# A three-layer decoder on 8 cores: inverse roots as logarithm and exponential on ScalarE, weight conversions spread, one residual moved ahead

## Chip, cores and metric

The kernel runs on all 8 cores of one Trainium2 chip (two dies of four cores). Every core takes 128 of the 1024 rows of the output, without talking to the others. The metric is the device time of the slowest core in microseconds (us); the three runs of the kernel before have a median of 201.97 us.

## What is computed

The reference, cut to what matters (B = 2 sequences of 512 rows, 128 channels):

```python
x = x + attn(layernorm(x), Wq, Wk, Wv, Wo)            # 16 heads of 64, 4 key heads, rotary, ALiBi
x = x + xattn(layernorm(x), context, mask, ...)       # 8 heads of 64, 32 context rows
x = x + ffn(layernorm(x), ...)
#   ffn: x = x + msa(layernorm(x) * w1 + b1)          16 heads of 8 channels
#        x = x + moe(layernorm(x) * w2 + b2)          8 experts, the one with the largest gate is taken, hidden 512, gelu
# layernorm(x) = (x - mean) / sqrt(var + 1e-5)
```

Layer norms therefore follow each other: one before the attention, one before the cross attention, two in a row before the inner attention (written as one with the variance scaled: 1 / sqrt(var * (1 + eps) + eps * eps)), and one before the experts. Each needs one inverse root of a variance for each row.

## The kernel before, in words

Work is laid out by hand, engine by engine, with semaphores between them. Each core holds its sequence's 512 rows as four tiles of 128 and computes keys and values for all of them; queries of the last stages are needed for its own tile alone.

- **Start.** VectorE (DVE in the profile) takes the moments of the rows (L878, L881), adds eps (L883), GpSimd (POOL) raises it to the power -0.5 (L1360), DVE scales the rows (L886), TensorE (PE) turns them (L658), and the first projections follow (L540). ScalarE (ACT) meanwhile splits weights into a high and a low part (L1174, L1191, L1192). DVE copies the position rows (L893, L928), and the SP queue moves them into place (L417).
- **Attention.** `attention_plan` (L101 to L170) writes one list, `PLAN`, of entries such as `("st", head, tile)`; every engine walks the same list and issues its own part of each entry, in that order. Heads are taken in 8 pairs. "sq" is a score product whose row maximum DVE takes (L565, L964), "st" the score product that ACT exponentiates (L597, L598, L1253), "sum" POOL's sum of probabilities (L1395), "pv" the product with the values (L605), "den" the denominators (L620), "denout" and "rc" their logarithm and exponential on ACT (L1268, L1276), "norm" the scaling on DVE (L971, L975), "wo" the output projection (L629; L638 for the last pair, in two halves) and "res" the residual addition (L982; L989 for the last pair).
- **Between the attention and the inner attention.** Each engine has a list of `cross(kind, f)` steps for the two halves f of the rows: moments and residual (DVE L989, L867, L870, L1004), inverse root (POOL L1415), scaling (L1008), turning (PE L680, ACT L1290), scores, softmax (ACT L1294), turning (PE L700, ACT L1298), product (L709), residual (L1029), moments of the double layer norm (L1036, L1037), inverse roots (POOL L1427, and L1428 for the core's own rows), scaling (L1042), turning (L719, ACT L1302). ACT converts the experts' second weights (four pieces of 128 x 1024) at L1284, between its last attention step and its first cross step; POOL takes their low parts at L1433.
- **Inner attention.** `INNER` orders "keys", "max", "rows", "score", "out" (PE L729, L739, L746, L756, L764); DVE takes maxima (L1068), ACT the exponentials (L1335).
- **Experts.** After the inner attention: turning (L797), denominators (L1085, L1086), turning (L801), projection (L804), residual and moments (L1089 to L1092), inverse root on POOL (L1435), scaling (L1094), gate and experts (L810 to L856). ACT loads the table of gelu at L1338, right after it has copied the inner attention's output (L1337).
- **Keeping TensorE awake.** `keep_warm(times, bank)` issues that many 128 x 128 products of ones into a bank that nobody reads (L648); it stands where PE waits.

The end of `PLAN` and of two engines' lists, as they stand before:

```python
put(H, 0, *[("pv", p + 1, t) for t in range(QT)], ("den", p + 1), ("wo", p), ("wo", p + 1, 0), ("wo", p + 1, 1))
put(H, 1, ("denout", p + 1, 0), ("rc", p + 1, 0), ("denout", p + 1, 1), ("rc", p + 1, 1),
    ("norm", p + 1, 0), ("norm", p + 1, 1), ("res", p), ("res", p + 1, 0))
# PE, cross("tr", 0):
for signal, value in ((a_lastres, 1), (a_lastres, 2), (s_stat, 2), (s_stat, 3)):
    keep_warm(12, STB[0])
    pe.wait_ge(signal, value)
```

## Time and profile before

| | us |
|---|---|
| median of 3 runs (201.94 to 202.22) | 201.97 |
| the profiled execution, its own time | 201.83 |
| its span on the slowest core, core 0 | 200.0 |
| spans of the eight cores | 196.7 to 200.0 |
| PE busy on core 0 | 183.6 (92%) |
| DVE, ACT, POOL busy | 130.5, 114.3, 105.9 |

The profile is of one execution. Its span runs from the first to the last instruction of a core; the device time has 1.83 us around it. The engines' busy times are sums over stages that have different limits. The "granted clock" is the share of 2.4 GHz that TensorE was allowed: 1.00 is 2.4 GHz, 0.50 is 1.2 GHz. In the rows of a timeline, the first number is the start in us from the span's start, the second the busy time of the row's instructions in us, and the bracket is the idle time of that engine before the row and what ended it.

### The profile page before, as it was taken

Reading aid. Unit: us, or ns where it says so; the run is one execution under the profiler, and the core shown is the slowest. Engines: PE = TensorE matmul, PEld = TensorE weight load, DVE = VectorE, ACT = ScalarE, POOL = GpSimd, SP = SyncE. Lnnn points to the kernel's source line nnn. Section 1 sums busy time; section 2 is a strip of 40 time slices with the busy share of each in tenths; the row PEclk is TensorE's granted clock in tenths of the full one; section 3 lists DMA queues with packets and bytes.
Section 4 is the critical chain, followed back from the end, with each engine's and each line's share of the span. In section 5 each row is a group of like instructions: output and inputs, shape, how many; then the busy total and the mean of one; then the engine's idle time right before and its main releaser. Section 6 shows DMA issues by size and latency. Waiting matters only on the chain. (4 is left out here: it accounts for less than half of the span.)

```text
span 200.0 us, 3283 instructions; the slowest of 8 cores (196.7 to 200.0 us)
## 1 busy us (share of the span) xinstructions
PE 183.6 (92%) x1184; PEld 122.2 (61%) x1184; DVE 130.5 (65%) x237; ACT 114.3 (57%) x208; POOL 105.9 (53%) x90
## 2 busy tenths in 40 slices
PE   7988689999999899999999999988999699988994
PEld 7856467745554655657466455375986256567974
DVE  1698859786988876949747431275866867216744
ACT  2399496796988566685546455292316547760030
POOL 7314757759675797676977574837021980003000
PEclk9999999999999999999999999999999969999999
DMA  4995063734233865673773000000000000000000
GB/s 75 269 249 132 2 157 70 192 68 98 54 117 108 193 155 141 176 185 100 186 123 105 1 3 3 0 2 0 3 0 3 0 0 0 3 0 3 0 0 13
DMA packets 10955, 14.95 MB, mean 75 GB/s; under 512 B 4187, under 2 KB 5467, under 8 KB 10908
## 3 DMA queue, kind: packets, MB, share of 16 engines
q1 hardware_dynamic: 10940, 14.75, 30.5%
q8 instruction: 9, 0.15, 0.3%
q14 instruction: 6, 0.05, 0.1%
HBM read 8.36 MB, written 0.07 MB: 42 GB/s over the span
## 5 line engine op out<-in xcount | busy, mean ns | idle before, releaser
L964 DVE TENSOR_REDUCE mneg<-bank 128x1 fp32r<-128x512 f32 x64 | 43.2, 686 | 20.3 <-PE bank L565 19.4
L1253 ACT ACTIVATE probs<-bank 128x512 f32<-128x512 f32 x64 | 37.9, 599 | 23.8 <-PE bank L598 23.1
L1395 POOL TENSOR_TENSOR psums<-psums,probs 128x512 f32<-128x512 f32 x32 | 45.2, 1413 | 8.7 <-ACT probs L1253 7.0
L565 PE MATMUL bank<-khaux,qaux 96*128 96x512 f32 x64 | 28.2, 448 | 5.0 <-DVE mneg L964 2.2
L605 PE MATMUL bank<-probs,vst 128*64 128x512 f32 x128 | 30.8, 604 | 0.0
L597 PE MATMUL bank<-qaux,khaux 97*128 97x512 f32 x64 | 28.6, 446 | 0.6 <-ACT probs L1253 0.5
L1395 POOL TENSOR_TENSOR psums<-probs 128x512 f32<-128x512 f32 x16 | 20.4, 1277 | 11.4 <-ACT probs L1253 11.4
L565 PEld LDWEIGHTS bank<-khaux,qaux 96*128 96x128 f32 x64 | 19.6, 309 | 11.2 <-DVE mneg L964 5.0
L598 PE MATMUL bank<-qfull,klohi 128*128 128x512 f32 x64 | 25.6, 399 | 0.0
L648 PE MATMUL bank<-onesb 128*128 128x128 bf16 x329 | 24.1, 235 | 1.4 <-DVE onesb L873 1.1
L648 PEld LDWEIGHTS bank<-onesb 128*128 128x128 bf16 x329 | 22.1, 107 | 2.9 <-DVE onesb L873 1.1
L597 PEld LDWEIGHTS bank<-qaux,khaux 97*128 97x128 f32 x64 | 12.1, 189 | 18.4 <-issue 13.3
L1216 ACT COPY rope_s<-bank 32x512 f32<-32x512 f32 x32 | 18.5, 577 | 3.6 <-PE bank L540 3.2
L605 PEld LDWEIGHTS bank<-probs,vst 128*64 128x64 f32 x128 | 7.8, 136 | 13.8 <-issue 11.0
L1386 POOL TENSOR_TENSOR qlo<-qk,qhi 128x512 fp32r<-128x512 f32 x7 | 8.9, 1277 | 10.6 <-ACT qhi L1232 10.6
L975 DVE TENSOR_TENSOR onorm<-otsb,rden 128x512 f32<-128x512 f32 x7 | 9.8, 1399 | 6.6 <-ACT rden L1276 6.6
L598 PEld LDWEIGHTS bank<-qfull,klohi 128*128 128x128 f32 x64 | 12.2, 190 | 1.3
L1068 DVE TENSOR_REDUCE mmax<-bank 128x1 fp32r<-128x512 f32 x16 | 10.3, 686 | 4.0 <-PE bank L739 4.0
L955 DVE TENSOR_TENSOR qk<-rope_c,rope_s 128x512 f32<-128x512 f32 x10 | 11.2, 1125 | 0.1
L1335 ACT ACTIVATE probs<-bank 128x512 f32<-128x512 f32 x16 | 8.6, 587 | 4.3 <-PE bank L756 4.3
L1435 POOL TENSOR_TENSOR rstd<-vareps,minus_half 128x1 f32<-128x1 f32 x1 | 0.6, 553 | 16.4 <-DVE vareps L1092 16.4
L739 PE MATMUL bank<-qfull 128*128 128x512 f32 x16 | 7.7, 537 | 1.0 <-DVE mmax L1068 0.5
(201 smaller groups left out, 297.1 us busy)
## 6 DMA issues: line engine op xcount, KB each, us to landing
qfull<-qhi SPq DMA_DIRECT2D x16, 128.0 KB, 2.4
qfull<-qlo SPq DMA_DIRECT2D x16, 128.0 KB, 2.4
warena<-in_w SPq DMA_DIRECT2D x4, 512.0 KB, 3.9
w2s<-in_w SPq DMA_DIRECT2D x4, 512.0 KB, 4.6
qaux<-qhi SPq DMA_DIRECT2D x15, 128.0 KB, 2.3
cossin<-in_cos_sin SPq DMA_DIRECT2D x1, 512.0 KB, 7.0
warena<-in_rest_w SPq DMA_DIRECT2D x1, 512.0 KB, 8.1
prepw<-in_prep_w SPq DMA_DIRECT2D x1, 512.0 KB, 10.0
```

What stands on the lines that cost most here:

```text
L565: nc.tensor.matmul(MAXB[t % 2][:], qaux[0:MROW, u].rearrange("k (q t) -> k t q", t=QT)[:, t], khaux[0:MROW, g], start=True, stop=True).the ...
L597: nc.tensor.matmul(STB[t % 2][:], khaux[0:MROW + 1, g, keys], qaux[0:MROW + 1, u], start=True, stop=False)
L598: nc.tensor.matmul(STB[t % 2][:], klohi[:, g, keys], qfull[:, u], start=False, stop=True).then_inc(a_st, 1)
L605: ins = nc.tensor.matmul(OUTB[HD * j:HD * j + HD, :], vst[:, t, p // 2], probs[:, (2 * p + j) % 4, t], start=(t == 0), stop=(t == QT - 1))
L648: nc.tensor.matmul(idle[:, 0:P], onesb[:], onesb[:], start=True, stop=True)
L955: nc.vector.tensor_tensor(qk[:, i % 2], rope_c[:, i % 2], rope_s[:, i % 2], ALU.add).then_inc(a_qk, 1)
L964: nc.vector.tensor_reduce(mneg[:, n % 2, t:t + 1], MAXB[t % 2][:], AX.X, ALU.max, negate=True).then_inc(a_mx, 1)
L975: nc.vector.tensor_tensor(onorm[:, p % 2], otsb[:, p % 2], rden[:], ALU.mult).then_inc(a_norm, 1)
L1068: nc.vector.tensor_reduce(mmax[:, n:n + 1], MAXB[n % 2][:], AX.X, ALU.max, negate=True).then_inc(m_mx, 1)
L1216: ins = nc.scalar.copy(rope_s[dst, i % 2], mb[src, :])
L1253: nc.scalar.activation(probs[:, n % 4, t], STB[t % 2][:], ACT.Exp, scale=HD ** -0.5).then_inc(a_exp, 1)
L1395: ins = nc.gpsimd.tensor_tensor(sums, probs[:, n % 4, 0] if t == 1 else sums, probs[:, n % 4, t], ALU.add)
```

## The change

Five parts.

1. **Roots.** 1 / sqrt(v + eps) is now exp(-0.5 * ln(v + eps)) on ACT: one Ln with the addition in its bias (a column of constants, `epscol`) and, for the double norm, the factor in its scale, and one Exp behind it, straight from the variances. DVE's additions of eps and POOL's powers go, at the start, in the two halves of both cross norms and before the experts. The inverse root of the core's own rows (`rown`) stays on POOL, with an addition on DVE ("var") behind the first half's scaling.
2. **Conversions.** Of the four pieces of the second weights, ACT converts two ahead of the last pair's "denout", one ahead of its first cross step, and one between the exponentials and the copy of the first turned half.
3. **Order at the end of the attention.** PE computes the seventh pair's "wo" ahead of the eighth pair's "den"; DVE adds the seventh pair's residual ahead of the eighth pair's two scalings.
4. **Before the experts.** ACT copies `yT` first, then makes the root, then loads the table of gelu. POOL's clearing of `otsb` stands ahead of its wait for the moments, its two steps on `acc` behind it.
5. **Keeping awake.** PE issues 12, 6 and 5 further products of ones in the inner attention: behind the fourth "max", behind the first "rows" and behind the sixth "max".

```diff
@@ attention_plan
-    put(H, 0, *[("pv", p + 1, t) for t in range(QT)], ("den", p + 1), ("wo", p), ("wo", p + 1, 0), ("wo", p + 1, 1))
+    put(H, 0, *[("pv", p + 1, t) for t in range(QT)], ("wo", p), ("den", p + 1), ("wo", p + 1, 0), ("wo", p + 1, 1))
     put(H, 1, ("denout", p + 1, 0), ("rc", p + 1, 0), ("denout", p + 1, 1), ("rc", p + 1, 1),
-        ("norm", p + 1, 0), ("norm", p + 1, 1), ("res", p), ("res", p + 1, 0))
+        ("res", p), ("norm", p + 1, 0), ("norm", p + 1, 1), ("res", p + 1, 0))
@@ tensor, inner attention
                 elif kind == "max":
                     max_scores(i)
+                    if i in (3, 5):
+                        keep_warm(12 if i == 3 else 5, STB[0])
                 elif kind == "rows":
                     max_rows(i)
+                    if i == 0:
+                        keep_warm(6, STB[0])
@@ vector
             for t in range(QT):
                 ins = nc.vector.bn_aggr(meanvar[:, t], stats[:, t])
-            own.link(ins)
-            nc.vector.tensor_scalar(vareps[:, 0], meanvar[:, :, 1], EPS, None, ALU.add).then_inc(s_stat, 1)
+            ins.then_inc(s_stat, 1)
...
                 elif kind == "stat":
                     dve.wait_ge(a_lastres, f + 1)
-                    moments(tiles, xres)
-                    nc.vector.tensor_scalar(vareps[:, 0, both], meanvar[:, both, 1], EPS, None, ALU.add).then_inc(s_stat, 1)
+                    moments(tiles, xres).then_inc(s_stat, 1)
...
                     dve.wait_ge(x_res, f + 1)
-                    moments(tiles, xres)
-                    if f == 0:
-                        nc.vector.tensor_scalar(vareps[:, 0, both], meanvar[:, both, 1], EPS, None, ALU.add)
-                    nc.vector.tensor_scalar(vareps[:, 1, both], meanvar[:, both, 1], 1.0 + EPS, EPS * EPS, ALU.mult, ALU.add)\
-                        .then_inc(f_stat, 1)
+                    moments(tiles, xres).then_inc(f_stat, 1)
...
+                elif kind == "var":
+                    dve.wait_ge(f_stat, 1)
+                    nc.vector.tensor_scalar(varown[:], meanvar[:, 0, 1:2], EPS, None, ALU.add).then_inc(f_var, 1)
...
-                      ("res", 0), ("fstat", 0), ("res", 1), ("fstat", 1), ("fnorm", 0), ("fnorm", 1), ("fturn", 1),
+                      ("res", 0), ("fstat", 0), ("res", 1), ("fstat", 1), ("fnorm", 0), ("var", 0), ("fnorm", 1), ("fturn", 1),
                       ("xin", 0)):
...
-            own.link(nc.vector.bn_aggr(meanvar[:, 0], stats[:, 0]))
-            nc.vector.tensor_scalar(vareps[:, 0, 0:1], meanvar[:, 0, 1:2], EPS, None, ALU.add).then_inc(g_stat, 1)
+            nc.vector.bn_aggr(meanvar[:, 0], stats[:, 0]).then_inc(g_stat, 1)
@@ scalar
+            def roots(stat, value, kind, tiles, done):
+                act.wait_ge(stat, value)
+                logs.link(nc.scalar.activation(lnvar[:, kind, tiles], meanvar[:, tiles, 1], ACT.Ln, scale=(1.0, 1.0 + EPS)[kind],
+                                               bias=epscol[:, kind:kind + 1]))
+                nc.scalar.activation(rstd[:, kind, tiles], lnvar[:, kind, tiles], ACT.Exp, scale=-0.5).then_inc(done, 1)
+
+            act.wait_ge(s_init, 1)
+            roots(s_stat, 1, 0, slice(0, QT), s_rstd)
             act.wait_ge(s_w[0], 16)
...
+            def second_weights(c):
+                act.wait_ge(e_w2, 64)
+                nc.scalar.copy(w2hi[:, c], w2s[:, c]).then_inc(e_w2hi, 1)
+
             for e in PLAN:
+                if e == ("denout", PAIRS - 1, 0):
+                    second_weights(0)
+                    second_weights(1)
                 attention(e)
-            act.wait_ge(e_w2, 64)
-            for c in range(HT):
-                nc.scalar.copy(w2hi[:, c], w2s[:, c]).then_inc(e_w2hi, 1)
...
-            for e in (("tr", 0), ("tr", 1), ("exp", 0), ("exp", 1), ("pt", 0), ("pt", 1), ("fturn", 0)):
+            for e in (("w2", 2), ("root", 0), ("root", 1), ("tr", 0), ("tr", 1), ("exp", 0), ("exp", 1), ("w2", 3),
+                      ("pt", 0), ("pt", 1), ("froot", 0), ("froot", 1), ("fturn", 0)):
...
             nc.scalar.copy(otsb[:, 0], OUTB[:]).then_inc(y_act, 1)
+            act.wait_ge(y_pe, 2)
+            nc.scalar.copy(yT, MISC[1][:, 0:P]).then_inc(y_act, 1)
+            roots(g_stat, 1, 0, slice(0, 1), g_rstd)
             nc.scalar.preload_act_table(ACT.Gelu_apprx_tanh)
             nc.scalar.activation(warm[:], ones[:, 0:1], ACT.Gelu_apprx_tanh)
-            act.wait_ge(y_pe, 2)
-            nc.scalar.copy(yT, MISC[1][:, 0:P]).then_inc(y_act, 1)
@@ gpsimd
-            pool.wait_ge(s_stat, 1)
-            nc.gpsimd.tensor_tensor(rstd[:, 0], vareps[:, 0], minus_half[:, 0], ALU.pow).then_inc(s_rstd, 1)
-            pool.wait_ge(s_rstd, 1)
...
-            for f in range(2):
-                pool.wait_ge(s_stat, 2 + f)
-                both = slice(2 * f, 2 * f + 2)
-                nc.gpsimd.tensor_tensor(rstd[:, 0, both], vareps[:, 0, both], minus_half[:, 0, both], ALU.pow).then_inc(s_rstd, 1)
...
-            for f in range(2):
-                pool.wait_ge(f_stat, f + 1)
-                both = slice(2 * f, 2 * f + 2)
-                nc.gpsimd.tensor_tensor(rstd[:, 1, both], vareps[:, 1, both], minus_half[:, 1, both], ALU.pow).then_inc(f_rstd, 1)
-            nc.gpsimd.tensor_tensor(rstd[:, 0, 0:1], vareps[:, 0, 0:1], minus_half[:, 0, 0:1], ALU.pow).then_inc(f_own, 1)
+            pool.wait_ge(f_var, 1)
+            nc.gpsimd.tensor_tensor(rown[:], varown[:], minus_half[:], ALU.pow).then_inc(f_own, 1)
...
-            pool.wait_ge(g_stat, 1)
-            nc.gpsimd.tensor_tensor(rstd[:, 0, 0:1], vareps[:, 0, 0:1], minus_half[:, 0, 0:1], ALU.pow).then_inc(g_rstd, 1)
             pool.wait_ge(m_qs, 1)
             nc.gpsimd.memset(otsb[:, 1], 0.0).then_inc(e_chosen, 1)
+            pool.wait_ge(g_stat, 1)
             nc.gpsimd.tensor_tensor(acc[:, 0], xres[:, 0], xin[:], ALU.add).then_inc(e_acc, 1)
```

## Rows read from the trace of the kernel before

**Rows 1.** Spans and mean granted clocks of three of the eight cores.
```profile
core 0: 200.0 us, clock 0.991
...
core 2: 196.7 us, clock 1.000
core 3: 199.2 us, clock 0.983
```

**Rows 2.** One stretch on PE, core 0: stretch, length, busy (x instructions), granted clock, DMA, GB/s.
```profile
161.00:164.00 3.00, 3.00 (x6) 0.52 0.00 0
```

**Rows 3.** The same view of core 3.
```profile
19.00:22.00 3.00, 3.00 (x14) 0.50 0.24 56
```

**Rows 4.** Timeline of core 0: first and last mark of the inner attention.
```profile
150.86 1.12 PE L773 MATMUL bank<-xnT,prepw 128*128 128x128 f32 x8
...
177.11 0.66 PE L797 MATMUL bank<-idnw,otsb 128*128 128x128 f32 x4 [0.71 <-ACT otsb L1337]
```

**Rows 5.** Timeline of core 3: the same two marks.
```profile
151.55 1.12 PE L773 MATMUL bank<-xnT,prepw 128*128 128x128 f32 x8
...
176.31 0.66 PE L797 MATMUL bank<-idnw,otsb 128*128 128x128 f32 x4 [0.70 <-ACT otsb L1337]
```

**Rows 6.** Timeline of core 0, first head: one step of POOL and one of DVE.
```profile
21.95 1.82 POOL L1379 TENSOR_TENSOR wlo<-warena,whi 128x768 fp32r<-128x768 f32 x1
21.96 2.35 DVE L955 TENSOR_TENSOR qk<-rope_c,rope_s 128x512 f32<-128x512 f32 x1
```

**Rows 7.** Timeline of core 1, start.
```profile
10.35 0.68 DVE L893 CAST w2s<-psums 16x1024 fp32r<-16x1024 f32 x1 [0.78 <-DMA psums<-in_aux_q]
...
12.15 0.41 ACT L1191 CAST whi<-warena 128x256 fp32r<-128x256 f32 x1 [0.66 <-DMA warena<-in_rest_w]
```

**Rows 8.** Timeline of core 0, end of the attention, PE and DVE.
```profile
128.96 1.03 PE L620 MATMUL bank<-psums,ones 128*64 128x512 f32 x4
...
129.92 1.16 PE L629 MATMUL bank<-wos,onorm 128*128 128x128 f32 x8
...
131.38 1.43 PE L638 MATMUL bank<-wos,onorm 128*128 128x128 f32 x8 [0.30 <-DVE onorm L971]
...
131.96 0.68 DVE L982 TENSOR_TENSOR xres<-bank,xres 128x512 f32<-128x512 f32 x1
...
134.49 1.51 PE L648 MATMUL bank<-onesb 128*128 128x128 bf16 x24 [0.34 <-DVE xres L989]
```

**Rows 9.** Timeline of core 0, ACT around its conversions.
```profile
130.04 0.38 ACT L1268 ACTIVATE dsb<-bank 128x256 f32<-128x256 f32 x1 [3.56 <-PE bank L620]
...
131.49 3.87 ACT L1284 CAST qaux<-w2s 128x1024 fp32r<-128x1024 f32 x4
...
144.36 0.58 ACT L1298 COPY qk<-bank 128x512 f32<-128x512 f32 x1 [1.47 <-PE bank L700]
```

**Rows 10.** Timeline of core 0, DVE between the moments and the second scaling.
```profile
149.03 0.17 DVE L1037 TENSOR_SCALAR vareps<-meanvar 128x2 f32<-128x2 f32 x1
...
150.04 0.60 DVE L1042 TENSOR_SCALAR xnorm<-xres,meanvar,rstd 128x128 f32<-128x128 f32 x2 [0.33 <-POOL rstd L1427]
```

**Rows 11.** Timeline of core 0, two ACT instructions as prices.
```profile
152.88 0.69 ACT L1313 ACTIVATE rope_c<-bank,splitc 128x512 fp32r<-128x512 f32 x1 [0.28 <-PE bank L729]
...
178.37 0.20 ACT L1339 ACTIVATE warm<-ones 128x1 f32<-128x1 f32 x1
```

**Rows 12.** Timeline of core 0, the root before the experts.
```profile
180.53 0.15 DVE L1092 TENSOR_SCALAR vareps<-meanvar 128x1 f32<-128x1 f32 x1
180.76 0.55 POOL L1435 TENSOR_TENSOR rstd<-vareps,minus_half 128x1 f32<-128x1 f32 x1 [16.40 <-DVE vareps L1092]
...
181.35 0.52 DVE L1094 TENSOR_SCALAR xnorm<-xin,meanvar,rstd 128x128 f32<-128x128 f32 x1 [0.67 <-POOL rstd L1435]
```

**Rows 13.** Timeline of core 0: PE's wait in the inner attention, ACT's wait among the experts.
```profile
157.91 0.40 PE L746 MATMUL bank<-idnr,mmax 128*1 128x128 f32 x4 [0.91 <-DVE mmax L1068]
...
186.28 0.48 ACT L1344 COPY otsb<-bank 128x384 f32<-128x384 f32 x1 [7.20 <-PE bank L817]
```

More of the change, by code:

```diff
@@ L342, in decoder_kernel @@
         x_pt, x_pT, x_o, x_res, x_add = (sem(f"x_{n}") for n in ("pt", "pT", "o", "res", "add"))
-        f_stat, f_rstd, f_own, f_nrm, f_tp, f_xT0, f_xT1 = (sem(f"f_{n}") for n in ("stat", "rstd", "own", "nrm", "tp", "xT0", "xT1"))
+        f_stat, f_rstd, f_var, f_own, f_nrm, f_tp, f_xT0, f_xT1 = (sem(f"f_{n}") for n in ("stat", "rstd", "var", "own", "nrm", "tp", "xT0", "xT1"))
         m_k, m_kr, m_kd, m_q, m_qr, m_qs, m_v, m_vd, m_zero = (
@@ L870, in moments @@
                     ins = nc.vector.bn_aggr(meanvar[:, t], stats[:, t])
-                own.link(ins)
+                return ins
             nc.vector.memset(onesb[:], 1.0).then_inc(s_ones, 1)
@@ L881, in _ @@
                 ins = nc.vector.bn_aggr(meanvar[:, t], stats[:, t])
-            own.link(ins)
-            nc.vector.tensor_scalar(vareps[:, 0], meanvar[:, :, 1], EPS, None, ALU.add).then_inc(s_stat, 1)
+            ins.then_inc(s_stat, 1)
             dve.wait_ge(s_rstd, 1)
@@ L1276, in attention @@
                     nc.scalar.activation(rden[:, cols], dsb[:, cols], ACT.Exp, scale=-1.0).then_inc(a_rc, 1)
+            def second_weights(c):
+                act.wait_ge(e_w2, 64)
+                nc.scalar.copy(w2hi[:, c], w2s[:, c]).then_inc(e_w2hi, 1)
             for e in PLAN:
+                if e == ("denout", PAIRS - 1, 0):
+                    second_weights(0)
+                    second_weights(1)
                 attention(e)
-            act.wait_ge(e_w2, 64)
-            for c in range(HT):
-                nc.scalar.copy(w2hi[:, c], w2s[:, c]).then_inc(e_w2hi, 1)
             def cross(kind, f):
-                if kind == "tr":
+                if kind == "root":
+                    roots(s_stat, 2 + f, 0, slice(2 * f, 2 * f + 2), s_rstd)
+                elif kind == "froot":
+                    roots(f_stat, 1 + f, 1, slice(2 * f, 2 * f + 2), f_rstd)
+                elif kind == "w2":
+                    second_weights(f)
+                elif kind == "tr":
                     act.wait_ge(x_tp, f + 1)
```

14 lines of the change are left out of this document (9 added, 5 removed).

## The prediction

> **What bounds the kernel now.** The view of the cores comes first, because the metric is the slowest of eight [rows 1]. Core 0 takes 200.0 us, core 3 199.2 and core 2 196.7, though all run the same instructions. So 3.3 us of the metric are not work but what happens to a core on its way. The forecast has to say what each part does to every core, and which core is then last.
>
> The views by stretch and the timelines say what sets the cores apart. On core 0 TensorE is granted 0.52 of its clock from 161 to 164 us, nearly the lower level of 1.2 GHz; just before, in the inner attention, PE stands waiting for maxima [rows 2, 13]. From L773 to L797 core 0 needs 177.11 - 150.86 = 26.25 us; core 3, at the full clock there, needs 176.31 - 151.55 = 24.76 [rows 4, 5]. This fall costs 1.49 us. Core 3 meets its fall earlier, at 0.50 from 19 to 22 us [rows 3], and reaches L773 0.69 us behind core 0. Core 0 in turn has lost time to a collision: DVE's addition L955 started 0.01 us after POOL's subtraction L1379 of 1.82 us and took 2.35 [rows 6], where another DVE addition of two 128 x 512 operands takes 0.68 [rows 8]. That is 1.67 us.
>
> Outside these accidents the stages around the attention are chains with one engine at work at a time. Where a part lies on such a chain its time counts in full, on all cores. Everywhere else it is free.
>
> **The start, 0 us.** The root gets shorter, but the steps behind it wait for transfers. On core 1 DVE's copy of position rows waits 0.78 us for their landing and ACT's next conversion 0.66 us for the remaining weights [rows 7]. Both waits only grow when the scaling ends earlier. On a core whose scaling is late some tenths could be won, and POOL's two clearings now run beside the moments: between -0.4 and +0.2, taken as 0.
>
> **The order at the end of the attention, +0.6 us.** PE goes from the eighth pair's value products straight into "den" at 128.96, with no slack between, and then into the seventh pair's "wo" for 1.16 us [rows 8]. In the changed order these 1.16 us stand ahead of "den". "denout", "rc", "norm" and the last "wo" (L638, at 131.38) hang on "den" one behind the other, so L638 moves to 132.54. Its first half is half of 1.43 us, so the residual L989 can start at 132.54 + 0.72 = 133.26. Before, it stood behind the seventh residual, 131.96 + 0.68 = 132.64 [rows 8]. What is gained is the 0.68 us of that residual on DVE; what is lost is more, and the sum is +0.6. The ends: if PE found those 1.16 us elsewhere, L989 could start at 131.38 + 0.72 = 132.10, -0.5; if something passes the delay on unshortened, +1.16.
>
> **The two roots behind it, -0.15 us.** They look like the change's aim, but PE covers them. After the second half's residual PE issues 24 products of ones, 1.51 us from 134.49, before it turns anything [rows 8]. The old root is ready under that cover and so is the new one. Without it the first root would be worth some 0.4. What remains is one addition of eps in front of the second half's residual on DVE, 0.17 for such an addition [rows 10]; I take 0.15.
>
> **The conversions, 0 us.** Four pieces take 3.87 us, 0.97 each [rows 9]. Two go where ACT waited 3.56 us for "den" [rows 9]. Behind them in ACT's queue stands only "denout", which now comes later still. The third runs while DVE makes the moments. Were it not done, the root would wait up to 0.97. The fourth goes where ACT stood 1.47 us before copying the turned half [rows 9], a cover with 0.5 us to spare; without it that copy and all behind it would be late by the rest. The low parts on POOL wait for a later signal anyway. SP and its transfers are touched by none of this.
>
> **The double norm, -0.5 us.** From the start of the last addition of eps at 149.03 to the scaling of the second half at 150.04 it is 1.01 us [rows 10]. On ACT an instruction on one column takes 0.20 [rows 11]. One whose bias is a column is dearer: 0.69 for 128 x 512 [rows 11] against 0.58 for a plain copy of that size [rows 9]. So Ln 0.31, Exp 0.20 and two hand-overs of 0.04 make 0.59, a gain of 0.42. The cheap end, with Ln at 0.20, is a gain of 0.53. The Trainium skill, "ScalarE: Activation LUTs", section "What ACT_TABLE_LOAD costs", puts an ACTIVATE with a pointer bias at about 280 ns and one with immediates at 186. By it (an estimate) the root would be 0.55 us and the gain 0.46.
>
> One more addition (or two, for the first half) leaves DVE ahead of the second residual, up to 0.17. That makes 0.59; the extra "var" on DVE hides behind the first scaling. Then PE's own products of ones, ahead of the first turning, are the next to be late, so I take 0.5. The ends are 0.2 and 0.65.
>
> **The inner attention, 0 us of work.** The 12 and 6 new products last 1.51 / 24 = 0.063 us each [rows 8], 0.76 and 0.38. The first lie in the 0.91 us in which PE waits for the maxima [rows 13], the next ones in the wait for the next keys, and the last 5 in a wait for DVE. If that cover is missing they cost 23 x 0.063 = 1.4 us at most. DVE and its maxima set the pace here and stay as they are.
>
> **Before the experts, -0.45 us.** The addition starts at 180.53, the scaling at 181.35, 0.82 us; the scaling itself takes 0.52 beside a POOL clearing [rows 12]. The new root of 0.59 gives 0.23 of the first. The clearing moves ahead, so that the scaling should take some 0.3, as a pass over 128 x 128 does in a pair of 0.60 [rows 10]: another 0.2. The table load moves behind the root. It used to fit between L797 at 177.11 and 178.37 [rows 4, 11], 1.26 us, and now ends near 182.5. ACT's next step is at 186.28 after an idle 7.20 [rows 13], so it costs nothing. POOL's steps on `acc` queue behind the moments, long before they are needed. The ends are 0.15 and 0.6.
>
> **The sum.** 0 + 0.6 - 0.15 - 0.5 - 0.45 = -0.5 us for every core, between about -1.8 and +1.3 with all ends added. Then the accident: the new products keep PE at work exactly where core 0's clock fell. I take it that it no longer falls there. Core 0 becomes 200.0 - 1.5 - 0.5 = 198.0, and core 3, whose falls lie elsewhere, is last with 199.2 - 0.5 = 198.7. The span shrinks by 1.3. The profiled execution took 201.83, the median is 0.14 above it, so I expect 201.97 - 1.3 = 200.7, rounded to 200.6 since core 3's own fall might be missed.
>
> **The rivals.** A difference under 0.2% (0.4 us) can't be told from none.
>
> *The clock's fall is not cured, 20%.* The products are too few, or the fall comes to another core. For it: eight cores fall at different places though they run the same program, so it hangs on more than the code. Against it: only this wait was followed by a fall late in the run. Then core 0 stays last at 200.0 - 0.5, and the time is 201.5, at the edge of no change. This is also the case in which that part does not do what it says.
>
> *Gains on all sides, 20%.* "den" loses less than I say (-0.5 in place of +0.6), or the shifted start spares core 3 its early fall, and the slowest core comes near core 2's 196.7. That gives 199.0 to 200.0; the middle is 199.5.
>
> *Slower through the collision, 10%.* Place: DVE's L955 against POOL's L1379 in the first head. Whoever starts first holds the other up. On core 0 0.01 us decided it [rows 6], and both sides hang on different transfers, so any shift of the start can turn it, either way. Price: 1.67 us. It decides when it falls on a core that also has core 3's falls: 199.2 - 0.5 + 1.67 = 200.4 of span, 202.3 us; with the order at its dear end, 202.8. The Trainium skill, "SBUF — State Buffer", section "SBUF: two separate sides", says that DVE and GpSimd share one port pair under a lock, held for a whole instruction, and the loser blocks. By that rule, the 2.35 us of rows 6 agree.
>
> **The numbers.** Forecast 50% (its own range 200.2 to 201.2), the two faster or equal rivals 20% each, the slower one 10%. Predicted: 200.6 us. The range 199.2 to 202.3 leaves out the best of the second rival and half of the slower. Faster by over 0.2%: the forecast, the second rival and a quarter of the first, 0.75; within 0.2%: 0.15; slower: 0.10.
>
> **What would show it.** In the timeline of the changed kernel: "den" right behind "wo" and about 1.2 us later relative to the last value product; L989's successor some 0.6 later; one Ln of about 0.3 and one Exp of about 0.2 for each root; scalings 0.6 us behind the last moments; no granted clock under 1.00 between L773 and L797 on any core, and 24.8 us between these marks on all. I am wrong if "den" is not delayed, if L773 to L797 grows on clean cores, if the spread of the cores stays at 3.3 us with a late fall in it, or if the first head shows a DVE addition over 2 us on the slowest core.

## The result, and the profile after

The changed kernel took 201.72 us (median of 17 runs), the kernel before 202.4 (17 runs on the same chips). The ratio is 0.9953, 95% interval 0.9931 to 0.9975: faster by half a per cent, 0.95 us. The medians are of all runs, while every ratio here leaves out the slow ones, in which a die took longer at a lower clock or the time was well above the fastest. The profiled execution took 201.09 with a span of 199.3 on its slowest core; before it was 201.83 and 200.0 [rows 1]. The forecast had asked for 1.4 us (201.97 to 200.6), so a third of it is missing.

The view of the cores (span and mean granted clock of each) comes first, since the slowest core is the metric:

```profile
core 0: 199.2 us, clock 0.990
...
core 3: 199.3 us, clock 0.991
core 4: 195.6 us, clock 1.000
```

The spread between cores is 3.7 us, a little wider than before. The last core is core 3, as forecast, at 199.3 where 198.7 was named, and only 0.1 us behind it comes core 0. No core fell late; every fall of the clock left begins between 14 and 24 us, in the first head.

The timeline of PE on core 3, the slowest: the first score product; the end of the attention and the first cross norm; the new products in the inner attention; the norm before the experts.

```profile
18.01 0.62 PE L566 MATMUL bank<-khaux,qaux 96*128 96x512 f32 x1 [1.88 <-DMA qaux<-w2s]
...
126.47 3.65 PE L606 MATMUL bank<-probs,vst 128*64 128x512 f32 x16
130.05 1.16 PE L630 MATMUL bank<-wos,onorm 128*128 128x128 f32 x8
131.14 1.08 PE L621 MATMUL bank<-psums,ones 128*64 128x512 f32 x4
133.61 1.43 PE L639 MATMUL bank<-wos,onorm 128*128 128x128 f32 x8 [1.39 <-DVE onorm L975]
134.88 2.84 PE L649 MATMUL bank<-onesb 128*128 128x128 bf16 x48
137.65 0.60 PE L676 MATMUL bank<-maskb,onesb 1*128 1x512 bf16 x2
138.18 0.44 PE L681 MATMUL bank<-idnw,xnorm 128*128 128x128 f32 x2
...
158.05 0.84 PE L649 MATMUL bank<-onesb 128*128 128x128 bf16 x12
159.12 0.40 PE L747 MATMUL bank<-idnr,mmax 128*1 128x128 f32 x4 [0.23 <-DVE mmax L1070]
...
181.18 0.33 PE L812 MATMUL bank<-idnw,xnorm 128*128 128x128 f32 x1 [0.20 <-DVE xnorm L1095]
```

The timeline of the other engines on the same core, at the end of the attention, the double norm and the norm before the experts:

```profile
131.32 0.69 DVE L986 TENSOR_TENSOR xres<-bank,xres 128x512 f32<-128x512 f32 x1 [3.46 <-PE bank L630]
...
134.43 0.42 DVE L993 TENSOR_TENSOR xres<-bank,xres 128x256 f32<-128x256 f32 x1 [0.15 <-PE bank L639]
...
135.69 0.29 ACT L1179 ACTIVATE lnvar<-meanvar,epscol 128x2 f32<-128x2 f32 x1 [0.94 <-DVE meanvar L875]
...
136.68 1.29 DVE L1011 TENSOR_SCALAR xnorm<-xres,meanvar,rstd 128x128 f32<-128x128 f32 x4
...
150.46 0.29 ACT L1179 ACTIVATE lnvar<-meanvar,epscol 128x2 f32<-128x2 f32 x1 [0.58 <-DVE meanvar L875]
...
150.78 0.20 ACT L1181 ACTIVATE rstd<-lnvar 128x2 f32<-128x2 f32 x1
...
151.02 0.60 DVE L1041 TENSOR_SCALAR xnorm<-xres,meanvar,rstd 128x128 f32<-128x128 f32 x2
...
180.00 0.18 DVE L1093 BATCH_NORM_AGGREGATE meanvar<-stats 128x2 f32<-128x6 f32 x1
180.22 0.29 ACT L1179 ACTIVATE lnvar<-meanvar,epscol 128x1 f32<-128x1 f32 x1 [1.45 <-DVE meanvar L1093]
...
180.78 0.35 DVE L1095 TENSOR_SCALAR xnorm<-xin,meanvar,rstd 128x128 f32<-128x128 f32 x1 [0.60 <-ACT rstd L1181]
```

How to read it. "wo" (L630) now runs ahead of "den" (L621), DVE adds the seventh residual (L986) while it would otherwise wait, and the last product (L639) and the first last residual (L993, at 134.43) come later. The root is one Ln of 0.29 to 0.30 and one Exp of 0.20 everywhere. At 134.88 the view merges 48 products of ones into one row: PE issues them in one piece, and only then the masks (L676) and the turning (L681). The scaling L1011 has run since 136.68, so the turning at 138.18 did not wait for the root. The 12 new products at 158.05 lie in the wait for the maxima: PE now stands for 0.23 us only, where it stood 0.91 [rows 13].

Each timeline, read from mark to mark, gives the table below. Every number is the same on all eight cores within 0.03 us, but for the late fall.

| from | to | before | after | forecast |
|---|---|---|---|---|
| first value product of the last pair | first last residual | 7.20 | 7.96 (+0.76) | +0.6 |
| first last residual | first cross score product | 4.69 | 4.65 (-0.04) | -0.15 |
| first cross score product | product with the values | 7.90 | 7.90 | 0 |
| product with the values | first query product of the inner attention | 5.59 | 5.07 (-0.52) | -0.5 |
| first query product | turning behind the inner attention | 24.75, core 0 26.25 | 24.75 on all eight | 0 and -1.5 |
| that turning | turning of the scaled rows | 4.81 | 4.38 (-0.43) | -0.45 |
| that | end | 18.1 | 18.1 | 0 |

The work between the marks got shorter by 0.23 us, not 0.5.

### The profile page after: what moved, and what is told of

Same layout as the page of the kernel before. It is cut to its first block, busy times and chain, and to the rows that moved or that the text cites. A ratio compares the mean times of both kernels' runs of the same rounds, so it can differ in the third digit from the quotient of the medians.

```text
span 199.3 us, 3331 instructions; the slowest of 8 cores (195.6 to 199.3 us)
## 1 busy us (share of the span) xinstructions
PE 183.9 (92%) x1207; PEld 122.8 (62%) x1207; DVE 127.7 (64%) x231; ACT 117.4 (59%) x220; POOL 101.6 (51%) x86
## 4 chain that ended last, share of the span: by engine, by line
PE 65%; DVE 13%; DMA 8%; ACT 6%; issue 5%; SPq 2%; DVEq 0%; ACTq 0%
PE bank L606 13%; PE bank L566 7%; PE bank L598 7%; PE bank L599 5%; PE bank L649 4%; DMA psums<-in_aux_q 4%; PE bank L621 3%; PE bank L861 3%; PE bank L630 3%; DMA qaux<-w2s 3%; DVE mneg L968 3%; DMA qaux<-qhi 2%; PE bank L740 2%; DVE mmax L1070 2%; ACT rope_s L1228 2%
## 5 line engine op out<-in xcount | busy, mean ns | idle before, releaser
L649 PE MATMUL bank<-onesb 128*128 128x128 bf16 x352 | 25.7, 234 | 1.1 <-DVE onesb L878 1.1
L649 PEld LDWEIGHTS bank<-onesb 128*128 128x128 bf16 x352 | 23.2, 106 | 3.1 <-issue 1.6
L1228 ACT COPY rope_s<-bank 32x512 f32<-32x512 f32 x32 | 18.5, 577 | 3.7 <-PE bank L541 3.2
L1407 POOL TENSOR_TENSOR qlo<-qk,qhi 128x512 fp32r<-128x512 f32 x7 | 9.0, 1280 | 11.3 <-ACT qhi L1244 11.3
L959 DVE TENSOR_TENSOR qk<-rope_c,rope_s 128x512 f32<-128x512 f32 x10 | 9.5, 953 | 0.1
L621 PE MATMUL bank<-psums,ones 128*64 128x512 f32 x32 | 8.6, 614 | 0.0
L986 DVE TENSOR_TENSOR xres<-bank,xres 128x512 f32<-128x512 f32 x7 | 4.8, 682 | 5.4 <-PE bank L630 5.4
```

The source lines that it names most:

```text
L621: ins = nc.tensor.matmul(mb[HD * j:HD * j + HD, :], ones[:], psums[:, (2 * p + j) % 4], start=True, stop=True)
L649: nc.tensor.matmul(idle[:, 0:P], onesb[:], onesb[:], start=True, stop=True)
L1228: ins = nc.scalar.copy(rope_s[dst, i % 2], mb[src, :])
```

## The experiments

Ratios are to the kernel before, which ran on the same chip each time. e1 to e4 share one chip, e5 to e8 another, and e9 to e12 a third. Mark to mark, as in the table, "end of attention" is the first row and "cross start" the second.

### What the new order costs

**e1_old_order**: the changed kernel with its third part undone.

```diff
-    put(H, 0, *[("pv", p + 1, t) for t in range(QT)], ("wo", p), ("den", p + 1), ("wo", p + 1, 0), ("wo", p + 1, 1))
+    put(H, 0, *[("pv", p + 1, t) for t in range(QT)], ("den", p + 1), ("wo", p), ("wo", p + 1, 0), ("wo", p + 1, 1))
...
-        ("res", p), ("norm", p + 1, 0), ("norm", p + 1, 1), ("res", p + 1, 0))
+        ("norm", p + 1, 0), ("norm", p + 1, 1), ("res", p), ("res", p + 1, 0))
```

> The changed kernel with its third part undone: den ahead of the seventh wo on PE, the seventh residual behind the two scalings on DVE. Theory (the order costs, because den waits for 1.16 us of wo): from the start of the last pair's value products to den it is 3.48 us again (4.67 in the changed kernel), to the first last residual 7.20 (7.96), and the time falls by about 0.7 us against the changed kernel, a ratio to before near 0.992. Rival (the order is free or helps, because DVE's residual is off its path): the stage to the residual stays at 7.96 or grows, and the time is that of the changed kernel or 0.5 us more.

Measured: 200.36 us against 202.43, ratio 0.9913 [0.9874, 0.9951]. End of attention 7.20, cross start 4.47: together 11.67, against 12.61 with the new order and 11.89 in the kernel before. So the order costs every core 0.94 us. It is more than the 0.76 seen in one stage. The other 0.18 lies in the next one, where PE's 48 products of ones end later behind the residual. In the change they start at 134.88, 0.45 us behind the first last residual at 134.43. With the old order, on core 3 of this kernel, they start 0.03 us ahead of it:

```profile
131.04 3.13 PE L649 MATMUL bank<-onesb 128*128 128x128 bf16 x48
```

```profile
131.07 0.42 DVE L993 TENSOR_TENSOR xres<-bank,xres 128x256 f32<-128x256 f32 x1
```

This run also shows the part of the cross roots without the new order: the cross start is 4.47 against 4.69 in the kernel before, a gain of 0.22. DVE ends the second half's residual 0.22 us sooner behind the first's, mainly because it no longer adds eps (0.17) between them. The time agrees with the marks (0.4% below the change, though the two intervals overlap). The change is better without this part.

**e3_one_bank**: PE's old order, but the seventh pair's "wo" is accumulated in the banks of the eighth pair's, and DVE's separate residual for it goes.

```diff
+    put(H, 0, *[("pv", p + 1, t) for t in range(QT)], ("den", p + 1), ("wo", p, "all"), ("wo", p + 1, 0), ("wo", p + 1, 1))
...
+                        for t in range(QT):
+                            nc.tensor.matmul(MAXB[t // 2][:, t % 2 * P:(t % 2 + 1) * P], onorm[:, p % 2, t * P:(t + 1) * P], wos[:, p],
+                                             start=(t % 2 == 0), stop=False)
...
-                                                   start=True, stop=True)
+                                                   start=False, stop=(t % 2 == 1))
```

> Old order of PE, and the seventh pair's output products go into the banks of the eighth pair's, which add to them, so that the seventh residual falls away on DVE. Theory (den is not delayed and the 0.68 us of DVE are gone, but PE's 48 products of ones, 2.84 us, stand between the last wo and the first turning and cap what is won): from the last value products to the first last residual 6.6 us (7.96 in the changed kernel), to the first score product of the cross attention about 11.6 (12.6 changed, 11.9 before); time 1.0 us below the changed kernel. Rival (the residual's time is passed on in full): to the score product 11.3 us and the time 1.4 us lower.

Measured: 200.33 us, ratio 0.989 [0.9845, 0.9934]. End of attention 6.73, cross start 4.65, together 11.38. The new order was after the 0.68 us of the residual on DVE's path [rows 8]; this gets it without the delay of "den". Against the kernel before, 0.47 us of it arrives at the first last residual, but against e1 only 0.29 is left at the first cross score product (11.38 against 11.67). The 48 products of ones keep the rest, though less than the theory had said: 11.6 was expected, and the rival's 11.3 is nearer.

### What covers the cross roots

**e4_fewer_waits**: fewer products of ones ahead of the first turning.

```diff
-                        for signal, value in ((a_lastres, 1), (a_lastres, 2), (s_stat, 2), (s_stat, 3)):
-                            keep_warm(12, STB[0])
+                        for signal, value, times in ((a_lastres, 1, 12), (a_lastres, 2, 12), (s_stat, 2, 6), (s_stat, 3, 0)):
+                            keep_warm(times, STB[0])
```

> The changed kernel with 12, 12, 6 and 0 products of ones instead of four times 12 ahead of the first turning. Theory (PE's own products, not the roots, are last there, so roots on ScalarE gained nothing in this stage until they are cut): from the first last residual to the first score product about 3.8 us instead of 4.65, and the time 0.8 us lower; if the clock falls for want of them, it shows as a granted clock under 1 from 136 to 150 us. Rival (roots or scalings are last): the stage stays at 4.65 us.

Measured: 200.65 us, ratio 0.9909 [0.9875, 0.9943]. The cross start is 3.86 instead of 4.65 and the end of attention unchanged at 7.96: 0.79 us for 18 products, of 0.06 us each and 1.1 us together. In the timeline of its core 2 the masks now wait for DVE's last moments (`meanvar`), and the turning follows right behind the masks:

```profile
134.24 1.84 PE L649 MATMUL bank<-onesb 128*128 128x128 bf16 x30
...
136.05 1.28 DVE L1011 TENSOR_SCALAR xnorm<-xres,meanvar,rstd 128x128 f32<-128x128 f32 x4
...
136.23 0.59 PE L676 MATMUL bank<-maskb,onesb 1*128 1x512 bf16 x2 [0.16 <-DVE meanvar L875]
```

So with 48 products their own end set the turning, and with 30 the moments set it. The first root is not the last even here: it is done at 135.58, and the scaling starts on DVE at 136.05, right behind the moments. What fewer products would give the kernel before, with its roots on POOL, was not run. So how much of the 0.79 needs the shorter roots is not shown. The granted clock stays at 1.00 in this stretch with 30 products as with 48.

**e9_conversions**: all four conversions together ahead of the first root.

```diff
-                if e == ("denout", PAIRS - 1, 0):
-                    second_weights(0)
-                    second_weights(1)
...
-            for e in (("w2", 2), ("root", 0), ("root", 1), ("tr", 0), ("tr", 1), ("exp", 0), ("exp", 1), ("w2", 3),
+            for e in (("w2", 0), ("w2", 1), ("w2", 2), ("w2", 3), ("root", 0), ("root", 1), ("tr", 0), ("tr", 1), ("exp", 0), ("exp", 1),
```

> The changed kernel, but with all four conversions of the second weights together ahead of the first cross step of ScalarE: behind the last reciprocal of the attention, ahead of the first root, as they stood before; only the root is on ScalarE now, too, so it queues behind them. My theory: four times 0.97 us hold ScalarE for 3.9 us from the last reciprocal, so that the first root starts one to two us behind the last moments of the first half, and even the cover of the 48 products of ones does not hide it: from the first last residual to the first cross score product 5.1 to 6.1 us on every core instead of 4.65, and the ratio to the kernel before 1.000 to 1.003 instead of 0.995. So the spreading is what makes the roots on ScalarE possible, and its worth is that delay, not a gain of its own. Rival: the products of ones hide it, 4.65 and 0.995.

Measured: cross start 5.08 on every core, just under the 5.1 to 6.1 expected; ratio 0.9968 [0.9934, 1.0003], below the 1.000 to 1.003 expected, and the interval tells it neither from the change nor from no change. In the timeline of its core 1 ACT converts for 3.87 us and the root starts behind it:

```profile
131.06 3.87 ACT L1292 CAST qaux<-w2s 128x1024 fp32r<-128x1024 f32 x4
...
132.74 0.25 DVE L875 BATCH_NORM_AGGREGATE meanvar<-stats 128x2 f32<-128x6 f32 x2
...
134.83 0.29 ACT L1179 ACTIVATE lnvar<-meanvar,epscol 128x2 f32<-128x2 f32 x1
...
135.39 1.12 DVE L1011 TENSOR_SCALAR xnorm<-xres,meanvar,rstd 128x128 f32<-128x128 f32 x4 [1.29 <-ACT rstd L1181]
```

The root starts 134.83 - 132.99 = 1.84 us behind the first half's moments, where it is 0.03 in the change, and the 48 products hide all but 0.43 of that. Spreading the conversions saves that 0.43; no other mark moves. It is what keeps the move of the roots to ACT free.

### The late fall of the clock

**e2_no_new_warm**: the changed kernel without the 23 new products. **e10_warm_only**: the kernel before with nothing but them.

```diff
                     max_scores(i)
+                    if i in (3, 5):
+                        keep_warm(12 if i == 3 else 5, STB[0])
...
                     max_rows(i)
+                    if i == 0:
+                        keep_warm(6, STB[0])
```

(e10 adds these lines, e2 takes them out.)

> The changed kernel without the 23 new products of ones in the inner attention. Theory (they cost nothing and prevent the late fall of the clock): cores at full clock need 24.75 us from the first query product to the turning of the output, as with them, and at least one core in eight shows a granted clock near 0.5 in this stretch and 26.2 us; the time is up to 1 us longer when that core is the slowest, nothing otherwise. Rival (they cost what they last, 1.4 us): the stretch falls to 23.4 us on clean cores. Rival (the fall was chance and they prevent nothing): all eight cores stay at 24.75 us.

> The kernel before with nothing but the 23 new products of ones in the inner attention (12, 6 and 5). My theory: the late clock fall is gone on all eight cores, 24.75 us from the first query product of the inner attention to its end on each of them, and since the rest of the change gives every core only 0.23 us, nearly the whole gain of the change comes from these products: ratio to the kernel before 0.992 to 0.997, with 0.994 as the middle. Rival: the falls are gone, but the core that is last has lost its time elsewhere (in the first head), and the ratio is 0.999 to 1.001; the gain would then come from the shorter roots.

Measured, e2: 202.97 us, ratio 1.0019 [0.9982, 1.0057], and five of eight cores with a late fall (26.03 to 26.32 us from the first query product to the turning). This is its core 2, PE by stretch (busy us, granted clock, DMA share, GB/s), and the wait ahead of the fall in its timeline:

```profile
158.00:160.00 2.00, 1.07 (x6) 1.00 0.00 0
160.00:162.00 2.00, 1.91 (x5) 0.67 0.00 0
162.00:164.00 2.00, 2.00 (x4) 0.50 0.00 0
```

```profile
157.78 0.40 PE L747 MATMUL bank<-idnr,mmax 128*1 128x128 f32 x4 [0.92 <-DVE mmax L1066]
```

With the products, core 3 of the changed kernel has PE busy for 1.74 us from 158 to 160, and the clock stays at 1.00:

```profile
158.00:160.00 2.00, 1.74 (x24) 1.00 0.00 0
160.00:162.00 2.00, 1.65 (x9) 1.00 0.00 0
162.00:164.00 2.00, 2.00 (x8) 1.00 0.00 0
```

Measured, e10: ratio 0.9973 [0.9937, 1.0008], and 24.73 to 24.77 us on all eight cores. The timed runs list the clock of every core too. A mean clock of 0.998 or more means that the core never fell for long; 0.983 or less that it fell twice or more, or once for about twice as long.

| kernel | products | executions x cores | never fell | 0.983 or less |
|---|---|---|---|---|
| before | no | 67 x 8 | 19% | 21% |
| e2 | no | 10 x 8 | 12% | 44% |
| e6 (below) | no | 9 x 8 | 17% | 24% |
| changed | yes | 12 x 8 | 47% | 15% |
| e10 | yes | 9 x 8 | 56% | 12% |

In the profiled executions of the three kernels without the products 9 of 24 cores fell between 159 and 165 us; in the eleven with them (the change and nine of its variants, and e10) none of 88. That the products end the late fall is shown. What this brings to the time of the slowest core is less certain. e2 against the change, 1.0019 against 0.9953, gives about 0.7%, 1.3 us, and the two intervals do not overlap. e10 alone gives 0.27%, 0.5 us, just outside the 0.992 to 0.997 expected, and its interval reaches no gain. The two middles are 0.5 and 1.3 us; the intervals allow more on both sides. If the rest of the change is worth the 0.23 us of the marks, 0.7 of its 0.95 us are left for the products. So most of the gain probably hangs on 23 products of ones, and e2 shows that without them there is none to be seen.

### The start and the collision

**e5_start_pool**: the changed kernel with the first root back on POOL (with DVE's addition of eps). **e6_start_act**: the kernel before with the first root alone on ACT, by the edit below; e5 has its reverse.

```diff
-            nc.vector.tensor_scalar(vareps[:, 0], meanvar[:, :, 1], EPS, None, ALU.add).then_inc(s_stat, 1)
+            ins.then_inc(s_stat, 1)
...
+            nc.scalar.activation(lnvar[:], meanvar[:, :, 1], ACT.Ln, bias=epscol[:]).then_inc(s_log, 1)
+            act.wait_ge(s_log, 1)
+            nc.scalar.activation(rstd[:, 0], lnvar[:], ACT.Exp, scale=-0.5).then_inc(s_rstd, 1)
...
-            nc.gpsimd.tensor_tensor(rstd[:, 0], vareps[:, 0], minus_half[:, 0], ALU.pow).then_inc(s_rstd, 1)
```

> The changed kernel with the first root as before (addition on DVE, power on POOL). Theory (the start is set by transfers): the first score product starts at 16 to 19 us with the same spread over the cores as in the changed kernel, DVE's third addition of the first head collides with POOL's subtraction (over 1.8 us instead of 0.68) on about a third of the cores, and the time is that of the changed kernel within 0.3 us. Rival (the new start brings the collisions and the late first products): the first score product at 16.5 to 16.9 us on seven of eight cores, at most one collision, and the time 0.5 to 1 us lower.

> The kernel before with the first root on ScalarE and nothing else. Theory (transfers set the start): time of the kernel before within 0.3 us, scaling of the rows about 0.5 us sooner, first score product not sooner. Rival (the new start causes collisions): three cores in eight collide and the time is 0.5 to 1 us above the kernel before.

Measured, e5: 0.9956 [0.9923, 0.999], as the change itself. e6: 202.07 us, 1.0000 [0.9974, 1.0026]. So no gain in time is seen from the root at the start, on either side. The scalings do start earlier on most cores (5.9 to 6.5 us from the span's start in the change, 5.8 to 7.4 before), but the first score product comes at 15.7 to 18.5 us in these four kernels. On all cores of the kernel before and on five of the change, what ends its wait is the transfer of the position rows: `[1.88 <-DMA qaux<-w2s]` in the row at 18.01 above.

The other three, cores 0, 2 and 7 of the change, show no such wait, because PE comes late itself. It has stood for POOL's low part of the weights, and its clock falls at 14 us. This is core 0, with the stretches around the wait:

```profile
14.24 0.79 PE L541 MATMUL bank<-xhi,wlo 128*128 128x512 f32 x1 [2.17 <-POOL wlo L1387]
```

```profile
12.00:14.00 2.00, 0.08 (x1) 1.00 1.00 239
14.00:16.00 2.00, 1.76 (x4) 0.53 0.49 150
```

Over the fourteen profiles of this document all 25 falls that begin from 14 to 17 us come behind such a wait, of 1.77 to 3.71 us, while 16 further cores waited as long without falling then. Waits as long stand on 37 of the 88 cores with the first root on ACT and on 4 of the 24 with it on POOL. This fits an earlier root that only lengthens the wait for weights behind it. It is a count over different chips, not an experiment. Among the timed runs of one chip, 68% of 72 cores never fell in e5 and 46% of 96 in e7, and their times are the same.

**e7_no_collision**: the changed kernel, with POOL's subtraction L1400 of 128 x 768 held back behind DVE's third addition.

```diff
+                        pool.wait_ge(a_qk, 3)
```

> The changed kernel; POOL's subtraction of 128 x 768 in the first head also waits for DVE's third addition, so that it can't start just ahead of it. Theory (a core that collides loses 1.3 to 1.7 us and is often the slowest): no such addition over 1.2 us on any core, the time 0.5 to 1 us below the changed kernel, ratio to before near 0.990. Rival (the collision is hidden behind transfers or paid elsewhere): the time of the changed kernel, because POOL's later subtraction delays the next projection instead.

Measured: 200.75 us, 0.9952 [0.9922, 0.9981]; no third addition over 0.90 us on any core, where the change has three of eight cores with 2.0 us or more (the kernel before has one, e5 and e6 have two each). This is the worst of the change's, its core 1:

```profile
21.77 1.82 POOL L1400 TENSOR_TENSOR wlo<-warena,whi 128x768 fp32r<-128x768 f32 x1
21.89 2.25 DVE L959 TENSOR_TENSOR qk<-rope_c,rope_s 128x512 f32<-128x512 f32 x1
```

POOL starts 0.12 us ahead and DVE's addition takes 2.25 us in place of 0.68. The Trainium skill, "SBUF — State Buffer", section "SBUF: two separate sides", describes a port pair that the two engines share under a lock held for a whole instruction; by that rule, the two rows agree. Yet no time comes back: the ratio is that of the change and not the 0.990 expected.

The collision does cost the core that it hits its full length. From the first score product to the last pair's first value product, 26 of 27 profiled cores with no fall there and a third addition under 0.8 us take 106.9 to 107.1 us. The 11 with an addition of 2.0 to 2.35 us take 108.3 to 108.6. In the change, core 0 lost 1.3 us so and ended 0.1 behind the last core. But something else takes the collision's place. None of the 29 profiled cores with a third addition over 1.7 us falls between 30 and 34 us; of the other 83, 26 do, and such a fall alone costs 0.9. In e7 three cores fall there, each of them for the second time (first between 15 and 18 us). They are its slowest, 198.4 to 198.9. Why the two exclude each other is open.

### The last norm

**e12_clear_late**: the changed kernel, POOL's clearing of `otsb` back behind its wait for the moments.

```diff
-            nc.gpsimd.memset(otsb[:, 1], 0.0).then_inc(e_chosen, 1)
             pool.wait_ge(g_stat, 1)
+            nc.gpsimd.memset(otsb[:, 1], 0.0).then_inc(e_chosen, 1)
```

> The changed kernel, but GpSimd clears the second half of otsb behind the moments of the last norm and not ahead of them, so that the clearing runs beside the scaling on VectorE again. My theory: the scaling takes 0.50 to 0.55 us instead of 0.35, and from the last value product of the inner attention to the turning of the scaled rows it is 4.53 to 4.58 us instead of 4.38 on every core: of the 0.43 us won before the experts, 0.15 to 0.2 come from the place of the clearing and the rest from the root. In the time of the slowest core that is 0.1%, less than the comparison can tell. Rival: the scaling takes 0.35 us wherever the clearing stands (4.38), and the whole 0.43 belongs to the root.

Measured: 4.72 us on every core from turning to turning, not 4.53 to 4.58; ratio 0.9964 [0.9924, 1.0003]. The size was off because the sum L1451 moves as well. In its core 2 the clearing takes 0.52 us beside the root, the sum then starts 0.01 us behind the scaling, and the scaling takes 0.69:

```profile
177.98 0.52 POOL L1450 MEMSET otsb<- 128x512 f32 x1 [14.73 <-DVE meanvar L1093]
...
178.46 0.69 DVE L1095 TENSOR_SCALAR xnorm<-xin,meanvar,rstd 128x128 f32<-128x128 f32 x1 [0.60 <-ACT rstd L1181]
178.47 0.45 POOL L1451 TENSOR_TENSOR cossin<-xres,xin 128x128 f32<-128x128 f32 x1
```

The same view of before and after splits the 0.43 us. From the last aggregate of the moments to the scaling it is 180.78 - 180.00 = 0.78 after and 1.04 before: 0.26 for the root. The rest, 0.17, is the scaling, 0.35 instead of 0.52 [rows 12].

### Put together

**e8_combined**: e3, e4 and e7's wait in one kernel.

> The changed kernel with the old order on PE, the seventh and eighth pair's output products in the same banks, 12, 12, 6 and 0 products of ones, and POOL waiting as in the kernel without collisions. Theory (the three gains are on one path and add): from the last value products to the first score product of the cross attention 10.6 us (12.6 in the changed kernel), 2.0 us less, and with the collisions gone a ratio to before near 0.98. Rival (with fewer products of ones the clock falls more, or one gain hides another): 11.4 us or a granted clock under 1 from 130 to 150 us, ratio 0.988.

Measured: 198.75 us, ratio 0.9836 [0.9801, 0.9871]. End of attention and cross start together are 6.72 + 3.86 = 10.58, against 12.61 in the change. It beats both kernels: 1.6% below the one before, 1.2% below the change.

**e11_warm_start**: e8 with more products of ones in the first head.

```diff
+                    if (i, turned) == (1, 1):
+                        keep_warm(16, ROWB)
...
-                        keep_warm(14, ROWB)
+                        keep_warm(32, ROWB)
...
+                        if n == 2:
+                            keep_warm(16, ROWB)
```

> The combined kernel of the run before (one bank for the two last value projections, fewer products ahead of the turnings, the subtraction of the key's low part held back), with more products of ones in the first head: 16 behind the first projection pair, 32 instead of 14 behind the third job, 16 ahead of the scores of the third position tile. My theory: on most cores the combined kernel loses 1.0 us in each of two stretches of low granted clock, 16 to 22 and 28 to 40 us; if idle time of TensorE in the first head is what goes ahead of them, they vanish, the clock is above 0.995 on all cores, the slowest span is near 195 and the ratio to the kernel before is 0.972 to 0.980 (0.984 without the products). Rival one: the falls stay, and the products do nothing: 0.984. Rival two: the products stand in the way of real ones, each core's way through the first head gets 0.5 to 1.5 us longer, and the ratio is 0.986 to 0.992.

Measured: 0.985 [0.9793, 0.9906], not to be told from e8 and above the 0.972 to 0.980 expected. Fewer cores fall: none of 48 has 0.983 or less, against 29% of 48 in e8, and 71% never fell, against 40%. The mean span over all cores and runs is 195.65 us, against 198.92 for the kernel before on the same chip, 3.3 less; in e8, on another chip, it is 195.60 against 198.22, 2.6 less. So the mean core does gain, but no gain of the slowest core is seen. On core 5, last with 198.5, PE stands idle for lack of weights, falls all the same, and then the 32 products are in the way of the score product:

```profile
14.00:16.00 2.00, 0.00 (x0) 0.93 0.34 93
16.00:18.00 2.00, 1.75 (x4) 0.50 0.07 23
```

```profile
16.25 0.79 PE L541 MATMUL bank<-xhi,wlo 128*128 128x512 f32 x1 [3.67 <-POOL wlo L1397]
...
18.98 2.04 PE L658 MATMUL bank<-onesb 128*128 128x128 bf16 x32
...
20.83 0.59 PE L570 MATMUL bank<-khaux,qaux 96*128 96x512 f32 x1
```

The score product starts right behind them, with no wait of its own. Sixteen new products stand ahead of PE's wait for the weights, and 3.67 us of it are left all the same: a wait that a late transfer makes is not filled by a fixed number of products. On a core that is late already the others cost up to their own time.

## Why the prediction came out as it did

The direction and the main reason held: no gain from the roots at the start, a real one from the double norm and before the experts, a loss from the order, and the cure of the late fall as the largest term. The size did not: 201.72 us lies 1.1 above the 200.6, inside the range, but 0.5 above the forecast's own range. Of the 1.1 us, 0.4 is the kernel before, which took 202.4 in this comparison and 201.97 in its first three runs. The forecast ratio, 200.6 / 201.97 = 0.9932, lies at the low end of the measured interval. The result is close to the time of the first rival (201.5), yet not by its mechanism, since no clock fell in the inner attention.

- **Start, 0.** Right in time (e5, e6). That the waits "only grow" came true too, and may not be free: the early falls follow the long ones.
- **Order, +0.6.** The step was right in kind, mis-sized. The last "wo" moved by 1.24 us (7.14 behind the first value product, 5.90 before) where 1.16 was put, and the residual started 0.82 behind it, not 0.72. That is +0.76 in the stage, and 0.94 with what it does to the next one (e1).
- **Two cross roots, -0.15.** It came to -0.04 in the change and to -0.22 with the old order (e1). The term was sound by itself. What was missing is that it and the order meet: with the new order all 48 products start behind the first residual, and their end sets the turning (e4).
- **Conversions, 0.** Right; undone, they cost 0.43 (e9).
- **Double norm, -0.5.** -0.52. The row that priced Ln at 0.31 gave 0.29, Exp 0.20 as taken. The Trainium skill, "ScalarE: Activation LUTs", section "What ACT_TABLE_LOAD costs", has about 280 ns for a pointer bias and 186 for immediates; these rows agree.
- **Inner attention, 0 of work.** Right: 24.75 us on clean cores with and without the products (e2, e10).
- **Before the experts, -0.45.** -0.43, split 0.26 and 0.17.
- **The sum, -0.5 for each core.** -0.23. Stage by stage, 0.16 of the 0.27 missing is in the order's and 0.11 in the cross roots'. By e1 the order alone cost 0.34 more than put, and the roots gave 0.07 more. So the order is the term that was mis-sized. The ends of the sum do not add up as stated either: those given for the parts come to about -2.3 and +2.3, with the inner attention's 1.4, and not to -1.8 and +1.3.
- **The accident, 1.3 us off the slowest core in all.** The late fall was cured (e2, e10), and core 3 became last, as put, which is luck: it is the last core in 3 of the 12 runs that the ratio rests on. The step took core 3's losses as fixed. In the profile after, core 3 has an early fall as before [rows 3], four other cores have one too, and core 3's first score product comes at 18.01 us, 1.2 later than before. Which core is last changes with each execution. Curing one kind of fall lowers the mean of the slowest by less than the 1.5 us that it costs the core it hits.
- **The rival through the collision, 10%.** It came up often: a DVE addition of 2.0 us or more on three of eight cores. Its price of 1.67 us was right for the core that it hits (1.3 to 1.7). But taking it away brought no time, since other falls stand in its place (e7).

Open: why some cores fall in the first head and others, with waits as long, do not. Waits for weights or for transfers stand ahead of many of the falls; on core 3, PE is busy for 0.13 us from 16 to 18 us, and the granted clock is 0.50 from 20 to 22.

```profile
16.00:18.00 2.00, 0.13 (x3) 1.00 0.48 100
18.00:20.00 2.00, 1.99 (x11) 0.91 0.96 213
20.00:22.00 2.00, 2.00 (x12) 0.50 0.07 16
```

Falls that begin before 17 us were seen on 27 of 88 profiled cores with the first root on ACT and on 2 of 24 with it on POOL, but e5 and e6 found no difference in time. How much of the change's gain the products carry is known only roughly: 0.5 us by e10, 1.3 by e2.

## What to carry to other kernels

Look first at what the faster step hands over to: here it was a fixed batch of 48 products of ones, the stage gained 0.04 us from the shorter roots, and cutting the batch gave 0.79. Be wary of putting work ahead of the head of a chain to free another engine at its tail: here it cost 0.94 us, and adding up in the same bank gained instead. When the metric is the slowest of eight cores, count over many runs what share of the cores meets each accident, and value a cure by that share and not by the one core that the profile shows.

## What was unexpected of the hardware

- One wait of 0.92 us in the inner attention came ahead of a fall to 1.2 GHz that cost 1.3 to 1.6 us on 9 of 24 cores, at the same place each time but not on each core; with 23 products of 0.07 us in the waits none of 88 cores fell there.
- A DVE scaling of 128 x 128 takes 0.35 us alone, 0.52 beside a clearing on POOL, and 0.69 beside an addition that POOL starts 0.01 us behind it.
- A POOL subtraction that holds up one DVE addition costs its core 1.3 to 1.7 us, yet none of the 29 cores with such an addition fell at 30 to 34 us, where 26 of the 83 others did.
